# TensorE's order in odd bodies: y begins and the first state sum in front of the expert layer's fifth tile

## The chip, the cores and the metric
One core of one Trainium2 chip runs the whole program. The metric is the device time in microseconds, the median of several executions of the same kernel.

## The reference
Input x has 8 images of 96 channels and 64x64 pixels (4096 tokens an image). Two layers follow each other.

```python
# expert layer, tokens of 96 channels
gates = top-2 of 4 experts by router logits, softmax over the two
out += gates[e] * (gelu(tokens @ fc1_w[e].T + fc1_b[e]) @ fc2_w[e].T + fc2_b[e])   # 4 experts, 192 hidden
x2 = x + scale * out
# state-space layer on layernorm(x2), forward and reversed in time
xr, z = split(x_in @ W_in);  xr = silu(causal conv of 4 taps over time + conv_b)
dt = softplus(xr @ W_xproj[:, :6] @ W_dt + b_dt);  B, C = the other 2 x 16 columns of xr @ W_xproj
h = exp(dt * A) * h + (dt * x) * B        # 192 channels x 16 states, one step a token
y = sum over the 16 states of h * C;  y = (y + xr * D) * silu(z);  out = y @ W_out
result = (forward + reversed) * 0.5 + x2
```

All of it is float32.

## The kernel before, in words
An image's time is cut into 8 chunks of 512 tokens, and each direction walks over them: 16 *bodies* an image, 128 in all, numbered n. The bodies come in pairs, an even and an odd one: two copies of the same code with a few differences, so in each image four forward even, four forward odd, four reverse even and four reverse odd bodies. The last four pairs of an image are the reverse ones. The five engines each have a program of their own, written out by hand in their order, and meet by semaphores alone (a semaphore counts up; a wait stands before the instruction that needs it).

A body's recurrence is on VectorE: 192 channels x 16 states are 3072 rows, 24 tiles of 128 rows (NT), in six batches of four. Each tile is one scan over 512 tokens (`scan`, L1164), which reads exp(dt A) from one of three PSUM banks that ScalarE fills (`exp_dA`, L933) and the product dt x B in a slot of X (four slots of one batch each; the product is POOL's `times_b`, L1235, for batches 0 and 1, and VectorE's, L1148, for batches 2 to 5). POOL then multiplies a whole batch by C (`times_c`, L1245). TensorE adds the states up with `sum_states(n, s, par)` (L692), one for each batch s: four matmuls, each in float32 and so two records in the profile, into the bank of y. The sum's end also frees the slot of X.

The bank of y (`p_y`) is one, used twice in a body: the low half of the channels (two batches, s = 0 and 1) and then the high half (s = 2 to 5). `y_begin(low, n, f, par)` (L682 to L686) starts it. It waits until the half before has been read out (semaphore s_ev), multiplies xr by the diagonal of D (L683), and in reverse bodies adds the forward result that SyncE loaded (yb, L686). `y_begin(1, ...)` of body n so waits for the read-out of the *high* half of body n-1, whose last sum stands in front of it in body n. In forward direction ScalarE reads the half out (`evacuate`, L938), in reverse direction VectorE does (`gate_y`, L1169).

The expert layer of the next image fills in beside all that, a piece of 512 tokens for each pair of bodies. It has six hidden tiles of 128 rows: `hidden(m, pc, u)` (L623 to L626) is W1 times the tokens, `gelu` (L852) is ScalarE's, `gate_rows(m, ...)` (L633) spreads the gates over a tile, `gate_hidden` (L1126) multiplies on VectorE, `expert_out(m, ...)` (L641) is W2. Tiles 0 to 2 are made in the even body, tiles 3 to 5 in the odd one, and m counts from 0: `hidden(4)` is the fifth.

All of TensorE's other results go through three work banks (`p_w`, WB = 3), whose uses in a body are listed by hand in the order in which they come (`bank_uses`, L85). In an odd body bank 2 holds, one after another, D1 (dt of the low channels), H3, H5, G4, G5 and U1, and bank 1 holds D0 (dt of the high channels), H4, G3, the output and U0. A new use waits until the reader of the one before has given the bank back. For D1 and D0 that is ScalarE's `copy_dt` (L914), for the hidden tiles gelu. The order of TensorE's other uses of the banks is untouched by y and by the state sums, which have a bank of their own.

ScalarE's order is a list over i = 0 to 23, one entry for each scan: at i = 5 copy_dt of the low channels, at i = 8 copy_dt of the high ones and a copy of B (L921), at i = 9 in forward bodies `evacuate` of the high half, at i = 11 the gelus (with a table load in front and another behind), at i = 13 in forward bodies `evacuate` of the low half. VectorE has a like list: in reverse bodies `gate_y` of the high half at i = 9 and of the low half at i = 13; `gate_hidden` of tile 3 at i = 13, tile 4 at i = 14, tile 5 at i = 17 in odd bodies.

TensorE's odd body, up to the place in question, is in its order: `expert_out` of tiles 0 to 2, `hidden(3)`, the last state sum of the body before, `hidden(4)`, `y_begin(1)`, the sums of batches 0 and 1, `hidden(5)`, `gate_rows(3)` and `gate_rows(4)`, `y_begin(0)`, and on in L777 to L790.

Of the kernel before, what the change touches and what calls it, by code (L numbers as in the profile page):

```python
# [48 lines left out]
def slot(par, s):  # L49

    return (2 * par + s) % SLOTS
# [79 lines left out]
def piece_uses(j):  # L131

    return Uses(PRO_PIECE, [j * count(PRO_PIECE, i) for i in range(WB)])
# [66 lines left out]
def moe_mamba(nc, A):  # L200
# [3 lines left out]
    with ctx:  # L204
# [145 lines left out]
        def body_number(img, q, rev, odd):  # L350
            return img * BODIES + q * 2 + (NCH * rev + odd)

        def piece_number(img, q, rev):
            return NCH + img * NCH + q + (NCH // 2) * rev
# [5 lines left out]
        def finished(img, q, rev, odd):  # L360

            if rev:
                return img, chunk_of(q, rev, odd) + 1, img * NCH + q * 2 + odd - 1
            return img - 1, 0, img * NCH - 1

        def next_image(img):

            return (img + 1) % IMGS
# [213 lines left out]
        def _(pe):  # L582
# [22 lines left out]
            def begin(u, name):  # L605

                bank, at = u.at[name]
                pe.wait_ge(s_pf[bank], at + 1)
                return p_w[bank]

            def ready(u, name, last):
                last.then_inc(s_pr[u.at[name][0]], 1)


            def gates_transposed(image, j, u):
                out = begin(u, "GT")
                for s in range(4):
                    last = mm(out[0:3 * E, P * s:P * s + P],
                              g3[:, bass.ds(image * (PIX // P) + (j * 4 + s), 1), :].rearrange("p o e -> p (o e)"),
                              identb[:, :], start=True, stop=True)  # L620
                ready(u, "GT", last)

            def hidden(m, pc, u):  # L623
                if m == 0:
                    pe.wait_ge(s_xp, pc * 16 + 16)
                ready(u, f"H{m}", mm(begin(u, f"H{m}")[:, :], w1[:, P * m:P * m + P], xp[:, :], start=True, stop=True))  # L626

            def gate_rows(m, u, gt):

                if m == 0:  # L630
                    bank, at = gt.at["GT"]
                    pe.wait_ge(s_pf[bank], at + 2)
                ready(u, f"G{m}", mm(begin(u, f"G{m}")[:, :], gsel[:, m, :], gT[:, :], start=True, stop=True))  # L633

            def expert_out(m, u, gu):
                if m == 0:
                    mm(begin(u, "Y2")[0:C, :], ident[0:C, 0:C], xp[:, :], start=True, stop=False)
                if gu is not None:
                    bank, at = gu.at[f"G{m}"]
                    pe.wait_ge(s_pf[bank], at + 2)  # L640
                mm(p_w[u.at["Y2"][0]][0:C, :], w2[:, m, :], hid[:, m, :], start=False, stop=False)  # L641

            def expert_bias(u):
                for s in range(3):
                    last = mm(p_w[u.at["Y2"][0]][0:C, :], b2s[:, s, :], gT[:, :], start=False, stop=(s == 2))
                ready(u, "Y2", last)

            def ln_mean(u):

                ready(u, "MU", mm(begin(u, "MU")[0:C, :], centre[:, :], x2p[:, :], start=True, stop=True))  # L650

            def ln_var(pc, u):
                pe.wait_ge(s_sqr, pc + 1)
                ready(u, "VAR", mm(begin(u, "VAR")[0:C, :], mean[:, :], sq[:, :], start=True, stop=True))
# [25 lines left out]
            def y_begin(low, n, f, par):  # L680

                pe.wait_ge(s_ev, n * 2 + (2 if low else 3))  # L682
                mm(p_y[:, :], diag[low][:, :], xr[low][0:(P, DR)[low], par, :], start=True, stop=False, skip_group_check=True)  # L683
                if f is not None:
                    pe.wait_ge(s_yl[low], f * 16 + 16)
                    mm(p_y[:, :], ident[:, :], yb[:, low, :], start=False, stop=False, skip_group_check=True)  # L686

            def sum_states(n, s, par):

                pe.wait_ge(s_hc, n * NB + (s + 2))  # L690
                for j in range(BATCH):
                    last = mm(p_y[GRP * j:GRP * j + GRP, :], red[:, :], X[:, slot(par, s), j, :], start=False,  # L692
                              stop=(s in (LOW - 1, NB - 1)), skip_group_check=True)
                last.then_inc(s_sum, 1)

            def finish(u, n, f, par):

                pe.wait_ge(s_ev, n * 2 + 4)
                pe.wait_ge(s_xf, f * 16 + 16)
                out = begin(u, "OUT") if u is not None else p_b  # L700
                mm(out[0:C, :], ident[0:C, 0:C], xf[:, :], start=True, stop=False)
                mm(out[0:C, :], wo0[:, :], yr0[:, :], start=False, stop=False)
                last = mm(out[0:C, :], wo1[:, :], yr1[:, par, :], start=False, stop=True)
                if u is not None:
                    ready(u, "OUT", last)
                else:
                    last.then_inc(s_tail, 1)
# [14 lines left out]
            with pe.Fori(0, NCH - 1) as j:  # L722
                u = piece_uses(j)
# [15 lines left out]
            def body(img, q, rev, odd, head, last, before, p0, u, even, ahead):  # L739
                fin = before == 1  # L740
                n, pc = body_number(img, q, rev, odd), piece_number(img, q, rev)
                par, nxt, j = odd, 1 - odd, q + (NCH // 2) * rev
                nrev = (rev == 1) != (last and odd == 1)
                urev = (rev == 1) != last
                nimg = next_image(img)
                f = img * NCH + q * 2 + odd if rev else None
                windows = (img * (BODIES // 2) + q + ((NCH // 2) * rev + 2)) * 16

                if odd:
                    for m in range(3):  # L750
                        expert_out(m, u, even)
                    hidden(3, pc, u)
                else:

                    expert_out(5, u, None)
                    expert_bias(u)
                    ln_mean(u)
                if before is not None:
                    sum_states(n - 1, NB - 1, nxt)
                if odd:  # L760
                    hidden(4, pc, u)
                else:
                    ln_var(pc - 1, u)
                    hidden(0, pc, u)
                    hidden(1, pc, u)
                y_begin(1, n, f, par)
                if not odd:
                    gates_transposed(nimg, j, u)
                    hidden(2, pc, u)
                sum_states(n, 0, par)  # L770
                sum_states(n, 1, par)
                if odd:
                    hidden(5, pc, u)
                    gate_rows(3, u, even)
                    gate_rows(4, u, even)
                    y_begin(0, n, f, par)
                    if fin:  # L777
                        finish(u, n - 1, finished(img, q, rev, odd)[2], nxt)
                    gate_rows(5, u, even)
                    sum_states(n, 2, par)  # L780
                    pe.wait_ge(s_win[par], windows)
                    project(0, par, urev, u)
                    project(1, par, urev, u)
                    expert_out(3, u, u)
                    if nrev:
                        project_z(0, nxt, u)
                        project_z(1, nxt, u)
                    expert_out(4, u, u)
                    sum_states(n, 3, par)
                else:  # L790
                    if fin:
                        finish(u, n - 1, finished(img, q, rev, odd)[2], nxt)
                    gate_rows(0, u, even)
                    gate_rows(1, u, even)
                    y_begin(0, n, f, par)
                    gate_rows(2, u, even)
                    pe.wait_ge(s_win[par], windows)
                    project(0, par, urev, u)
                    sum_states(n, 2, par)
                    project(1, par, urev, u)  # L800
                    if nrev:
                        project_z(0, nxt, u)
                    sum_states(n, 3, par)
                    if nrev:
                        project_z(1, nxt, u)
                project_dt(par, u, ahead)
                sum_states(n, 4, par)
# [510 lines left out]
```

## Time and profile before

| what | us |
|---|---|
| median of 3 executions | 6504.09 |
| lowest and highest | 6497.11, 7755.59 |
| profiled execution | 6514.91 |
| its span, first to last instruction | 6513.1 |
| mean granted clock of TensorE in it | 0.822 of full speed |

The times of the timeline rows are from the span's start. A row of the timeline may merge several instructions (xN); the text in brackets behind it is the idle time of the engine before it and what ended that.

### The profile page before, as it was taken

The numbers are of one execution on the slowest core, as the hardware profiler recorded it, in microseconds if no ns is written. First come the engines' busy times: TensorE is split into PE (matmuls) and PEld (weight loads), VectorE is DVE, ScalarE is ACT, GpSimd is POOL, SyncE is SP. The second block draws the span as 40 slices with busy tenths as digits, with TensorE's granted clock in tenths as the row PEclk, the third lists the DMA queues.
The fourth block names the chain that finished last, engine by engine and source line by source line (L and its number), as shares of the span: only waits on it lengthen the run. The fifth ranks groups of instructions, "written<-read, shape, count | busy, mean of one in ns | idle before, by whom it ended". The sixth has DMA issues, their size and how long they took to land.

```text
span 6513.1 us, 68858 instructions
## 1 busy us (share of the span) xinstructions
PE 5198.4 (80%) x14285; PEld 1535.2 (24%) x14285; DVE 5462.6 (84%) x4732; ACT 4440.9 (68%) x6729; POOL 4843.2 (74%) x1869
## 2 busy tenths in 40 slices
PE   7868788877888788777888788877877788887787
PEld 6222222222222122222222222221222222222222
DVE  1149888898898978998898988889889988989887
ACT  0447767776777767777677767777677776777675
POOL 0038777787778878787777878888787877788777
PEclk9877788787987878887887779887788878887888
DMA  2046665666666665666666666666667665666665
GB/s 87 24 117 149 163 151 145 164 147 155 158 154 158 161 151 143 167 149 167 144 157 160 147 153 153 157 155 163 146 149 169 149 163 144 158 159 149 157 147 137
DMA packets 426416, 965.27 MB, mean 148 GB/s; under 512 B 56032, under 2 KB 56281, under 8 KB 393032
## 3 DMA queue, kind: packets, MB, share of 16 engines
q1 hardware_dynamic: 426056, 961.49, 61.4%
q14 instruction: 259, 2.12, 0.1%
q8 instruction: 101, 1.65, 0.1%
HBM read 777.18 MB, written 184.11 MB: 148 GB/s over the span
## 4 chain that ended last, share of the span: by engine, by line
PE 32%; DVE 29%; issue 21%; ACT 11%; DMA 3%; POOL 2%; SPq 1%; DVEq 1%; ACTq 1%; POOLq 0%; PEld 0%; PEldq 0%
DVE X L1164 17%; PE ps L662 8%; DVE X L1148 7%; PE ps L626 6%; PE ps L692 6%; ACT ps L933 4%; PE ps L683 4%; DVE ps L1136 2%; ACT L843 2%; DVE hid L1126 2%; PE ps L686 2%; PE ps L601 2%; PE ps L667 2%; DMA y_d<-yf 1%; POOL X L1235 1%
## 5 line engine op out<-in xcount | busy, mean ns | idle before, releaser
L1245 POOL TENSOR_TENSOR X<-X,cR 128x2048 f32<-128x2048 f32 x768 | 3473.7, 4523 | 61.9 <-POOL carry L1243 0.2
L1164 DVE TENSOR_TENSOR_SCAN X<-ps,carry,X 128x512 f32<-128x512 f32 x2688 | 3271.2, 1267 | 282.6 <-ACT ps L933 272.2
L933 ACT ACTIVATE ps<-hi,amat 128x512 f32<-128x512 f32 x2048 | 1383.6, 685 | 1233.4 <-DVE X L1164 1221.9
L1235 POOL TENSOR_TENSOR X<-lo,bR 128x2048 f32<-128x2048 f32 x258 | 1169.4, 4533 | 146.7 <-PE ps L692 80.6
L1148 DVE TENSOR_TENSOR X<-hi,ps 128x2048 f32<-128x2048 f32 x512 | 1160.4, 2266 | 0.0
L692 PE MATMUL ps<-X,red 128*32 128x512 f32 x6144 | 1060.8, 790 | 111.2 <-POOL X L1245 110.3
L662 PE MATMUL ps<-win,w_u 97*128 97x512 f32 (+1 forms) x2080 | 1087.9, 674 | 66.5 <-ACT xf L870 55.9
L626 PE MATMUL ps<-xp,w 96*128 96x512 f32 x864 | 663.1, 870 | 517.1 <-ACT S L914 465.4
L1243 POOL COPY carry<-X 128x4 f32<-128x4 f32 x768 | 143.8, 187 | 1118.7 <-DVE X L1164 1114.9
L933 ACT ACTIVATE ps<-lo,amat 128x512 f32<-128x512 f32 x1026 | 690.7, 677 | 84.2 <-DVE X L1164 52.1
L1126 DVE TENSOR_TENSOR hid<-ps,hid 128x512 f32<-128x512 f32 x432 | 291.7, 677 | 358.8 <-PE ps L633 358.6
L662 PEld LDWEIGHTS ps<-win,w_u 97*128 97x128 f32 (+1 forms) x2080 | 366.1, 187 | 771.9 <-issue 686.7
L683 PE MATMUL ps<-xr,dg 64*128 64x512 f32 (+1 forms) x512 | 412.2, 898 | 142.0 <-ACT yf L938 141.4
L1164 DVE TENSOR_TENSOR_SCAN X<-ps,X 128x512 f32<-128x512 f32 x384 | 444.7, 1205 | 86.5 <-ACT ps L933 68.1
L852 ACT ACTIVATE hid<-ps,b 128x512 f32<-128x512 f32 x432 | 275.8, 685 | 238.7 <-PE ps L626 236.6
L641 PE MATMUL ps<-hid,w 128*96 128x512 f32 x862 | 427.4, 609 | 3.8 <-issue 3.6
L626 PEld LDWEIGHTS ps<-xp,w 96*128 96x128 f32 x864 | 191.0, 259 | 932.9 <-ACT S L914 690.4
L692 PEld LDWEIGHTS ps<-X,red 128*32 128x32 f32 x6144 | 158.1, 127 | 869.6 <-issue 570.2
L843 ACT ACT_TABLE_LOAD x265 | 340.0, 1283 | 4.6
L1217 POOL TENSOR_TENSOR xnp<-xc,sq 96x512 f32<-96x512 f32 x71 | 89.9, 1266 | 331.2 <-ACT sq L878 331.2
L676 PE MATMUL ps<-xr,wd 128*96 128x512 f32 (+1 forms) x520 | 284.4, 629 | 60.6 <-ACT xr L883 33.3
L650 PE MATMUL ps<-x2p,centre 96*96 96x512 f32 x142 | 126.6, 990 | 249.4 <-ACT x2p L859 249.4
(111 smaller groups left out, 4653.8 us busy)
## 6 DMA issues: line engine op xcount, KB each, us to landing
hi<-hi_d SPq DMA_DIRECT2D x516, 512.0 KB, 8.5
lo<-lo_d SPq DMA_DIRECT2D x516, 256.0 KB, 4.5
bR<-bc_d SPq DMA_DIRECT2D x516, 256.0 KB, 7.3
cR<-bc_d SPq DMA_DIRECT2D x516, 256.0 KB, 10.2
hi_d<-S SPq DMA_DIRECT2D x258, 256.0 KB, 11.0
lo_d<-S SPq DMA_DIRECT2D x129, 256.0 KB, 2.0
y_d<-yf SPq DMA_DIRECT2D x128, 256.0 KB, 10.7
yb<-y_d SPq DMA_DIRECT2D x128, 256.0 KB, 3.6
```

Source lines behind the costliest of these rows:

```text
L626: ready(u, f"H{m}", mm(begin(u, f"H{m}")[:, :], w1[:, P * m:P * m + P], xp[:, :], start=True, stop=True))
L641: mm(p_w[u.at["Y2"][0]][0:C, :], w2[:, m, :], hid[:, m, :], start=False, stop=False)
L662: last = mm(out[0:m, :], w_u[:, t, a:a + m], win[:, par, at:at + CH], start=(t == 0), stop=(t == TAPS - 1))
L683: mm(p_y[:, :], diag[low][:, :], xr[low][0:(P, DR)[low], par, :], start=True, stop=False, skip_group_check=True)
L692: last = mm(p_y[GRP * j:GRP * j + GRP, :], red[:, :], X[:, slot(par, s), j, :], start=False, stop=(s in (LOW - 1, NB - 1)), skip_group_che ...
L843: nc.scalar.preload_act_table_set("natural_log_exp_and_others")
L933: A_(p_a[i % RING][:, :], dt, ACT.Exp, scale=amat[:, column(i):column(i) + 1]).then_inc(s_exp, 1)
L1126: free(u, f"G{m}", V.tensor_tensor(hid[:, m, :], begin(u, f"G{m}")[:, :], hid[:, m, :], ALU.mult))
L1148: V.tensor_tensor(X[:, slot(par, s), :, :], hi[:, par, HIGH:2 * HIGH, :], p_b[:, :].unsqueeze(1).to_broadcast([P, BATCH, CH]), ALU.mult).t ...
L1164: V.tensor_tensor_scan(h, a, h, 0.0 if head else carry[:, i:i + 1], ALU.mult, ALU.add).then_inc(s_scan, 1)
L1235: G.tensor_tensor(batch(par, s), lo[:, LOW:2 * LOW, :].unsqueeze(1).to_broadcast([P, 2, 2, CH]), quads(bR, par, s), ALU.mult).then_inc(s_b ...
L1245: G.tensor_tensor(batch(par, s), batch(par, s), quads(cR, par, s), ALU.mult).then_inc(s_hc, 1)
```

## The change
In TensorE's program for odd bodies, `hidden(4)` moves from in front of `y_begin(1)` to behind the sum of batch 0. Even bodies and the other engines' programs are not touched.

```diff
                 if before is not None:
                     sum_states(n - 1, NB - 1, nxt)
-                if odd:
-                    hidden(4, pc, u)
-                else:
+                if not odd:
                     ln_var(pc - 1, u)
                     hidden(0, pc, u)
                     hidden(1, pc, u)
                 y_begin(1, n, f, par)
                 if not odd:
                     gates_transposed(nimg, j, u)
                     hidden(2, pc, u)
                 sum_states(n, 0, par)
+                if odd:
+                    hidden(4, pc, u)
                 sum_states(n, 1, par)
                 if odd:
                     hidden(5, pc, u)
```

## Rows read from the trace of the kernel before
**Rows 1.** The page: busy us of the engines, and shares of the chain.
```profile
PE 5198.4 (80%) x14285; PEld 1535.2 (24%) x14285; DVE 5462.6 (84%) x4732; ACT 4440.9 (68%) x6729; POOL 4843.2 (74%) x1869
...
PE 32%; DVE 29%; issue 21%; ACT 11%; DMA 3%; POOL 2%; SPq 1%; DVEq 1%; ACTq 1%; POOLq 0%; PEld 0%; PEldq 0%
```
**Rows 2.** Waits of VectorE: waiter, releaser, us in total, times, longest us.
```profile
DVE hid L1126 <- PE ps L633: 358.6, 160, 16.4
DVE X L1164 <- ACT ps L933: 340.2, 113, 8.5
DVE yr L1169 <- PE ps L692: 136.8, 47, 11.3
```
**Rows 3.** Waits of TensorE.
```profile
PE ps L626 <- ACT S L914: 465.4, 175, 4.7
...
PE ps L683 <- ACT yf L938: 141.4, 68, 3.3
```
**Rows 4.** Timeline of TensorE in a forward odd body: start us, us, what.
```profile
2933.08 2.08 PE L626 MATMUL ps<-xp,w 96*128 96x512 f32 x2 [3.99 <-ACT S L914]
2935.09 2.07 PE L683 MATMUL ps<-xr,dg 64*128 64x512 f32 x2
2937.09 2.94 PE L692 MATMUL ps<-X,red 128*32 128x512 f32 x16
2939.96 1.13 PE L626 MATMUL ps<-xp,w 96*128 96x512 f32 x2
2941.02 0.38 PE L633 MATMUL ps<-gT,gsel 12*128 12x512 bf16 x1
```
**Rows 5.** Timeline of ScalarE in the same body.
```profile
2932.45 0.58 ACT L914 ACTIVATE S<-ps 128x512 f32<-128x512 f32 x1
...
2934.06 0.58 ACT L938 ACTIVATE yf<-ps 128x512 f32<-128x512 f32 x1
...
2937.36 1.26 ACT L852 ACTIVATE hid<-ps,b 128x512 f32<-128x512 f32 x2
2941.13 0.69 ACT L852 ACTIVATE hid<-ps,b 128x512 f32<-128x512 f32 x1 [2.51 <-PE ps L626]
```
**Rows 6.** Timeline of VectorE in the same body.
```profile
2941.44 0.69 DVE L1126 TENSOR_TENSOR hid<-ps,hid 128x512 f32<-128x512 f32 x1 [1.58 <-PE ps L633]
```
**Rows 7.** Timeline of TensorE in a reverse odd body.
```profile
3986.57 2.08 PE L626 MATMUL ps<-xp,w 96*128 96x512 f32 x2 [3.81 <-ACT S L914]
3988.58 2.07 PE L683 MATMUL ps<-xr,dg 64*128 64x512 f32 x2
3990.58 2.07 PE L686 MATMUL ps<-yb,ident 128*128 128x512 f32 x2
3992.58 2.56 PE L692 MATMUL ps<-X,red 128*32 128x512 f32 x16
```
**Rows 8.** Timeline of VectorE in the same reverse odd body.
```profile
3986.37 0.67 DVE L1169 TENSOR_TENSOR yr<-ps,sz 128x512 f32<-128x512 f32 x1
...
3995.22 0.69 DVE L1169 TENSOR_TENSOR yr<-ps,sz 128x512 f32<-128x512 f32 x1 [1.27 <-PE ps L692]
3996.55 0.69 DVE L1126 TENSOR_TENSOR hid<-ps,hid 128x512 f32<-128x512 f32 x1 [0.64 <-PE ps L633]
```
**Rows 9.** Windows, forward odd body: busy of PE, PEld, DVE, ACT, POOL; granted clock; DMA.
```profile
2933.10:2936.50 3.40, 3.40 (x4) 0.98 (x4) 3.40 (x3) 3.26 (x6) 3.40 (x1) 0.50 1.08 230
...
2939.30:2941.00 1.70, 1.70 (x10) 0.30 (x2) 0.56 (x1) 0.00 (x0) 1.70 (x1) 1.00 1.09 227
```
**Rows 10.** Timeline of TensorE in the first odd body: two state sums.
```profile
474.35 3.64 PE L692 MATMUL ps<-X,red 128*32 128x512 f32 x16
```
**Rows 11.** VectorE at the end of three reverse odd bodies, in time order.
```profile
1648.01 2.46 DVE L1164 TENSOR_TENSOR_SCAN X<-ps,carry,X 128x512 f32<-128x512 f32 x2 [6.29 <-ACT ps L933]
...
4018.55 2.46 DVE L1164 TENSOR_TENSOR_SCAN X<-ps,carry,X 128x512 f32<-128x512 f32 x2 [3.91 <-ACT ps L933]
...
5631.24 2.46 DVE L1164 TENSOR_TENSOR_SCAN X<-ps,carry,X 128x512 f32<-128x512 f32 x2 [6.36 <-ACT ps L933]
```

## The prediction
> **What bounds the kernel now.** I read the page's busy shares and its chain first. No engine is full: VectorE is busy 5462.6 us of 6513.1, TensorE 5198.4, and the chain that ended last is split between TensorE (32%), VectorE (29%) and issue (21%), so work passes from engine to engine and no stream simply runs on [rows 1]. Then the waits of VectorE: 358.6 us in 160 waits for the gate rows of the experts (L633), 340.2 us for ScalarE's exponentials (L933) and 136.8 us for the state sums (L692) [rows 2]. VectorE paces a body and gives time away where TensorE is late. TensorE itself waited 465.4 us in L626 (the expert layer's tiles) for ScalarE's copy of dt (L914), and 141.4 us in L683 (y begins) for ScalarE's evacuation of y (L938) [rows 3]. The change exchanges which of these two comes first, in half of the bodies.
>
> Then I read the timelines of two odd bodies, a forward and a reverse one. Forward: TensorE sits idle 3.99 us, starts the fifth tile (hidden(4)) at 2933.08, then y begins at 2935.09, the sums of states 0 and 1 follow at 2937.09, hidden(5) at 2939.96, and the gate rows of tile 3 (L633) at 2941.02 [rows 4]. There is no hole between 2933.08 and 2941.02: the five pieces are one chain of 7.94 us, and VectorE waits 1.58 us at its end, until 2941.44 [rows 6]. So whatever makes that chain begin later makes VectorE later. Reverse: the same, with a second matmul in y (L686); the chain begins at 3986.57 [rows 7], VectorE waits 1.27 us at 3995.22 for the sum of state 1 (L1169 reads the low half of y) and 0.64 us at 3996.55 for the gate rows [rows 8].
>
> **What the new order waits for.** y begins needs the bank of y to be free, that is the high half of the body before to have been read out. Who does that differs by direction, and this decides the case.
>
> Forward (32 of the 64 odd bodies; in each image four): ScalarE reads it out, in its own order after the copy of dt. The copy ends at 2932.45 + 0.58 = 2933.03, and hidden(4) starts 0.05 later; the evacuation (L938) ends at 2934.06 + 0.58 = 2934.64 [rows 4, 5]. Today this wait is covered: hidden(4) takes 2.0 us, to 2935.09, and y never sees it. After the change nothing stands in front of y, and y starts at 2934.69. The chain begins 2934.69 - 2933.08 = 1.61 us later, with exactly the same matmuls in it: two for the tile, two for y, sixteen for the two sums, two for hidden(5). A part of TensorE's order is exchanged; nothing is removed. What was cover (hidden(4) beside the evacuation) is gone.
>
> Reverse (the other 32): VectorE reads the high half (L1169) at 3986.37 for 0.67 us, to 3987.04 [rows 8]. y would start at 3987.09, hidden(4) started at 3986.57: 0.52 us later [rows 7]. The second input of y (yb) stood ready: L686 follows L683 without a hole.
>
> **What the exchange gives back.** y and the sum of state 0 come up to 0.4 us (2935.09 - 2934.69) plus nothing else earlier forward, and 1.5 us reverse (3988.58 - 3987.09). Who waits for them? The sum of state 0 frees a slot that VectorE writes two batches later (L1148), and in the list of VectorE's waits that line does not stand; and it lets SyncE issue one load of y in reverse that is needed only in the next body. The bank of y is read after the sum of state 1, which comes behind hidden(4) as before. So the gain is nothing. POOL is not waited for either: batch 0's product is finished before the sum starts now, and the sum would start at most 0.4 or 1.5 us earlier. SyncE's and POOL's programs are the same; SyncE's next wait on this stretch is hidden(5)'s, ahead of a load for the next body, hence covered by the rest of the body. The copies of dt come as now; hidden(4) just no longer waits for them.
>
> **What is queued behind y's wait.** On TensorE: sum 0, hidden(4), sum 1, hidden(5), gate rows. hidden(4)'s reader is ScalarE's gelu of tile 4. Its table load and gelu of tiles 3 and 4 ran from 2937.36 on, and the gelu of tile 5 then waited till 2941.13 for hidden(5) [rows 5]. After the change hidden(4) ends near 2934.69 + 2.0 + 1.8 + 2.0 = 2940.5 with slow matmuls, or about a microsecond less with fast ones; ScalarE's gelu of tile 4 moves there, still before hidden(5) is done. That delay is hidden behind the gelu of tile 5, which is late by the chain's delay in any case. So VectorE's added wait is that of the chain, not more.
>
> **The size of a delay depends on the clock.** In the forward body TensorE's granted clock is 0.50 (1.2 GHz) in 2933.1 to 2936.5 and 1.00 (2.4 GHz) in 2939.3 to 2941.0 [rows 9]: after the idle time it works at the low level for about six microseconds, then rises. A tile costs 2.0 us at the low level and 1.06 at the high one (2939.96 to 2941.02) [rows 4]. Three cases:
> - The rise stays at its moment. Then 1.61 us more of slow work falls behind it and costs half: 0.8 us forward and 0.26 reverse.
> - The rise moves with the start of the chain. Then everything shifts: 1.61 and 0.52.
> - The rise comes so late that the whole chain is slow: forward 2.0 (y) + 3.64 (two sums, [rows 10]) + 2.0 + 2.0 = 9.6 us from 2934.69, so the gate rows come at 2944.3 instead of 2941.02, 3.3 us late. Reverse, with the second matmul of y: 2.0 + 2.0 + 3.6 + 2.0 for the sum of state 1 and 2.0 for hidden(5), 11.6 us from 3987.09, so the gate rows come at 3998.7 and not near 3996.13 (0.42 before VectorE's 3996.55, the distance that the forward rows show): 2.6 late.
>
> I take the middle one: where the rise stands differs from body to body (in the first odd body the two sums took 3.64 us, all at the low level, and not 2.94 [rows 4, 10]), so over 64 bodies a chain that starts later should meet it later by about as much. The Trainium skill, in "TensorE: Matmul & The Clock Gate", Part 1, says that the low clock is the default and that activity releases it; the trace agrees (low after the 3.99 us of idle, high after some six of work). By that rule the rise moves with the start and the sum is the one below; with a rise that stays it would be half.
>
> **The sum.** 32 x 1.61 = 51.5 us forward, 32 x 0.52 = 16.6 us reverse, together 68 us. Does it stay on the path? VectorE has no slack after the gate rows: the work in front of the body's end (the copy that frees TensorE's bank, silu, the exponentials) is started by its scans, and ScalarE waits for these. So a body late in the middle ends late by the same. On the profiled execution's 6514.9 us this gives 6583; that execution stands 10.8 us above the median of 6504.1, so on the median 6572, 1.0% slower. A measurement of this kernel can tell about 2% (130 us) from no change, so this is "within 2%".
>
> **Rivals.**
> (A) *The rise moves by a whole low stretch in nearly all odd bodies.* 32 x 3.3 + 32 x 2.6 = 189 us: 6693, 2.9% slower. It decides (over 130 us) where the mean odd body loses over 2.03 us. For it: the idle time before the chain grows from 3.99 to 5.6 us forward, and in the first odd body the two sums ran slow throughout [rows 10]. Against: the reverse bodies' idle time grows by half a microsecond only, and a rise that already comes late can't be late again.
> (B) *The rise stays where it is.* 32 x 0.8 + 32 x 0.26 = 34 us: 6538. For it: chain and rise are not tied to each other exactly; against: the time at the low level follows TensorE's idle time, and that grows too.
> (C) *The shifted bodies meet the clock better, and the time is not above before.* The place: the projections at the end of reverse odd bodies. In 11 of the 32 (the first and the last shown) VectorE waits about 6.3 us at the end for the exponentials; in a body whose projections run at the high clock it waits 3.91 [rows 11]. If a shift rid all 11 of it, 11 x 2.4 = 27 us come back, and as much again would have to come from the even bodies to make up for 68, or with (B)'s 34 almost nothing more: 6538 - 27 = 6511, and 6495 with a few even bodies. It decides from where those stretches give back over 34 (B) or 68 us. For it: body lengths of one kind differ by microseconds with the clock; against: nothing in the change makes it go that way and not the other.
> (D) *Another wait already sets the chain* (the gelu, POOL's product): then nothing changes, 6504. Against: no idle time stands within the chain.
>
> **Chances.** Forecast (0 to 2% slower, chain shift): 0.61; (B) 0.14; (A) 0.13; (C) 0.10; (D) 0.02. The likeliest's own range, with clock luck of some 35 us either way, is 6535 to 6610; for 8 in 10 I take 6500 to 6650, which holds (B), most of (C) and a partial (A). Faster by over 2% would need all of (C) and more: 0.03. Slower by over 2%: (A), 0.13. Within: 0.84.
>
> **What would show it.** In the new profile TensorE's idle time before the chain in forward odd bodies should be about 5.6 us (3.99 + 1.61), released by ScalarE's L938 in L683; L626's wait for L914 should fall by about half (hidden(4) no longer waits) and L683's for L938 rise by some 32 x 5 us. In reverse L683 waits for VectorE's L1169. VectorE's wait for L633 rises by about 1.6 us in each forward odd body and its wait for L692 by 0.5 in each reverse one. ScalarE should wait for hidden(4) in L852. I'm wrong if VectorE's waits don't grow, if y starts before 1.6 us after the copy of dt, or if the granted clock's share changes so that even bodies gain or lose more than the odd ones.

## The result, and the profile after

| | before | after |
|---|---|---|
| median, us | 6500.6 (4 runs) | 6573.4 (4 runs) |
| profiled execution: span, us | 6513.1 | 6571.1 |
| mean granted clock of TensorE | 0.822 | 0.819 |
| ratio | | 1.0118, 95% interval 1.0098 to 1.0138 |

1.2% slower. The forecast was 6572 us. The total is right. The wait that was forecast came in every odd body, but the total is made of other parts than the ones that were added up, as shown below. One of the four executions before, of 7755.6 us, was in a slower state and is left out of the ratio, which stands for 76 us; the profiled execution before was 18 us above the 6497.1 us that is the median of the other three, so the two traces differ by only 58 us.

The page of the kernel after, busy us of the engines and shares of the chain: the same work, on the same engines, in a longer span.

```profile
PE 5200.7 (79%) x14285; PEld 1518.4 (23%) x14285; DVE 5463.5 (83%) x4732; ACT 4450.0 (68%) x6729; POOL 4845.0 (74%) x1869
...
PE 32%; DVE 29%; issue 21%; ACT 12%; DMA 2%; DVEq 1%; SPq 1%; POOL 1%; ACTq 1%; POOLq 0%
```

Waits of VectorE after (us in total, times, longest): the gate rows cost it 48 us more than in [rows 2], 44 of them in forward odd bodies; the state sum 23 more, all of it and more in reverse even bodies (37 us), while in reverse odd ones that wait became 14 us shorter; the exponentials 25 less.

```profile
DVE hid L1126 <- PE ps L633: 407.0, 161, 16.4
DVE X L1164 <- ACT ps L933: 315.7, 115, 8.4
DVE yr L1169 <- PE ps L692: 160.1, 54, 11.0
```

Waits of TensorE after: what L626 waited for the copy of dt in [rows 3] (465.4 us) went down to 251.0, and L683 waits 318.8 us (141.4 before) for ScalarE's read-out and 121.3 for VectorE's. The wait was exchanged, and the idle time in front of the chain became longer.

```profile
PE ps L683 <- ACT yf L938: 318.8, 103, 5.6
PE ps L626 <- ACT S L914: 251.0, 108, 4.6
...
PE ps L683 <- DVE yr L1169: 121.3, 33, 4.4
```

Timeline of TensorE, the forward odd body of [rows 4]:

```profile
2966.98 2.07 PE L683 MATMUL ps<-xr,dg 64*128 64x512 f32 x2 [5.50 <-ACT yf L938]
2968.98 1.93 PE L692 MATMUL ps<-X,red 128*32 128x512 f32 x8
2970.85 2.08 PE L626 MATMUL ps<-xp,w 96*128 96x512 f32 x2
2972.85 1.08 PE L692 MATMUL ps<-X,red 128*32 128x512 f32 x8
2973.86 1.13 PE L626 MATMUL ps<-xp,w 96*128 96x512 f32 x2
2974.92 0.38 PE L633 MATMUL ps<-gT,gsel 12*128 12x512 bf16 x1
```

The chain of five pieces lasts from 2966.98 to 2974.92, 7.94 us, as long as before to the hundredth. What changed is the idle time ahead of it, 5.50 and not 3.99, ended by the read-out (L938) instead of the copy of dt. ScalarE in the same body:

```profile
2964.74 0.58 ACT L914 ACTIVATE S<-ps 128x512 f32<-128x512 f32 x1
...
2966.35 0.58 ACT L938 ACTIVATE yf<-ps 128x512 f32<-128x512 f32 x1
...
2972.96 0.69 ACT L852 ACTIVATE hid<-ps,b 128x512 f32<-128x512 f32 x1 [2.63 <-PE ps L626]
```

The read-out ends 1.61 us behind the copy (2966.93 and 2965.32), and the gelu of tile 4 now waits 2.63 us for hidden(4), which hurts nobody. VectorE, in the same body, waits 3.20 us where it waited 1.58 [rows 6]: 1.62 more.

```profile
2975.34 0.69 DVE L1126 TENSOR_TENSOR hid<-ps,hid 128x512 f32<-128x512 f32 x1 [3.20 <-PE ps L633]
```

Timeline of TensorE in a reverse odd body after the change, and then VectorE's. The chain starts behind VectorE's read-out and not behind the copy of dt [rows 7, 8]:

```profile
4021.25 2.07 PE L683 MATMUL ps<-xr,dg 64*128 64x512 f32 x2 [3.91 <-DVE yr L1169]
...
4030.48 0.39 PE L633 MATMUL ps<-gT,gsel 12*128 12x512 bf16 x1
```
```profile
4029.56 0.69 DVE L1169 TENSOR_TENSOR yr<-ps,sz 128x512 f32<-128x512 f32 x1 [1.45 <-PE ps L692]
```

**Where the 58 us of the profiled spans lie.** Every 24th scan in the order of time begins a body. Cut there and added up, the bodies give this (us; the mean body in brackets, 32 of each kind):

| | before | after | difference |
|---|---|---|---|
| forward odd | (47.19) | (48.23) | +33 |
| forward even | (44.77) | (45.37) | +19 |
| reverse odd | (49.63) | (48.70) | -30 |
| reverse even | (48.48) | (49.62) | +37 |
| forward half | 2942.7 | 2995.3 | +52.6 |
| reverse half | 3139.5 | 3146.2 | +6.7 |

The forward half is 52.6 us longer (51.5 forecast), but a third of that stands in even bodies. In a forward odd body the chain starts on the mean 1.61 us later, counted from the body's first scan, as forecast; it is itself 0.25 us shorter, so the gate rows come 1.36 us later, and VectorE's wait for the exponentials at the body's end is 0.3 us shorter, so the body is 1.0 us longer. In the reverse half the bodies that hold the change became *shorter* and those that don't became longer: in a reverse odd body the chain starts 0.52 us later, as forecast, but is 0.94 us shorter on the mean (8.97 and not 9.91), so the gate rows come 0.42 us *earlier*. There is no idle time in these chains; of their mean length 8.0 us were at the low clock before and 5.8 after (forward 7.1 and 6.4). What makes the clock rise sooner in the chain no run settles. Over both halves the odd bodies, which hold the change, are 3 us longer in sum, and the even ones 56 us.

The even bodies' code is untouched, and there the granted clock is what differs. Two reverse even bodies of the kernel after, of one image, each up to VectorE's read-out of the low half of y (timeline of VectorE; the first took 45.0 us in all, the second 50.5):

```profile
3983.05 0.67 DVE L1169 TENSOR_TENSOR yr<-ps,sz 128x512 f32<-128x512 f32 x1
...
4082.66 0.69 DVE L1169 TENSOR_TENSOR yr<-ps,sz 128x512 f32<-128x512 f32 x1 [5.44 <-PE ps L692]
```

And the windows of these bodies (us, busy of PE, PEld, DVE, ACT, POOL, then the granted clock): in the first it rises before y begins, in the second it stays at 0.50 for 20 us, from before y begins to just before VectorE's read-out of its low half.

```profile
3973.50:3986.00 12.50, 10.42 (x38) 2.83 (x37) 11.42 (x10) 11.38 (x17) 9.74 (x5) 1.00 1.03 231
4062.00:4082.00 20.00, 19.03 (x42) 4.58 (x42) 15.18 (x13) 14.04 (x23) 14.85 (x6) 0.50 0.87 204
```

The first body of each reverse half is long in every trace (over 53 us). Leaving these out, 24 reverse even bodies remain. Of these 6 were long (over 46 us) before and 13 after; their time over 45 us adds up to 29 and 65 us. That is nearly all of the +37. In all traces of this case together, the bodies of this kind that took 45 us had at most 7 us at the low clock, and those of 49 us or more had 17 to 20 us. The -30 of the odd bodies has two parts: 17 us less of waiting for the exponentials (of the eleven waits of 6.3 us at the end [rows 11] none is left after the change, and fourteen are of about 4.7), and 14 us less of waiting for the state sum, as the shorter chain gives it.

### The profile page after: what moved, and what is told of

It reads as the page before. It is cut to its first block, busy times and chain, and to the rows that moved or that the text cites. A ratio compares the mean times of both kernels' runs of the same rounds, so it can differ in the third digit from the quotient of the medians.

```text
span 6571.1 us, 68858 instructions
## 1 busy us (share of the span) xinstructions
PE 5200.7 (79%) x14285; PEld 1518.4 (23%) x14285; DVE 5463.5 (83%) x4732; ACT 4450.0 (68%) x6729; POOL 4845.0 (74%) x1869
## 4 chain that ended last, share of the span: by engine, by line
PE 32%; DVE 29%; issue 21%; ACT 12%; DMA 2%; DVEq 1%; SPq 1%; POOL 1%; ACTq 1%; POOLq 0%
DVE X L1164 17%; PE ps L662 8%; DVE X L1148 7%; PE ps L626 6%; PE ps L692 5%; ACT ps L933 4%; PE ps L683 4%; DVE ps L1136 2%; PE ps L686 2%; PE ps L601 2%; DVE hid L1126 2%; PE ps L667 2%; ACT L843 2%; DMA y_d<-yf 1%; PE ps L641 1%
## 5 line engine op out<-in xcount | busy, mean ns | idle before, releaser
L662 PE MATMUL ps<-win,w_u 97*128 97x512 f32 (+1 forms) x2080 | 1073.3, 666 | 65.6 <-ACT xf L870 55.9
L626 PE MATMUL ps<-xp,w 96*128 96x512 f32 x864 | 658.5, 866 | 299.6 <-ACT S L914 251.0
L683 PE MATMUL ps<-xr,dg 64*128 64x512 f32 (+1 forms) x512 | 424.9, 924 | 440.1 <-ACT yf L938 318.8
L626 PEld LDWEIGHTS ps<-xp,w 96*128 96x128 f32 x864 | 190.5, 258 | 701.2 <-ACT S L914 378.9
```

Of the source, the lines that this page charges most:

```text
L662: last = mm(out[0:m, :], w_u[:, t, a:a + m], win[:, par, at:at + CH], start=(t == 0), stop=(t == TAPS - 1))
```

## The experiments

Theory 1: the chain in an odd body begins when y may begin, and each body pays that delay. Theory 2: most of the time comes from where the clock's low stretches fall. Ratios are to the kernel before, on the same chip. The first four runs shared one chip, the next four (e5, e8, e6, e9) a second and the last four a third, so between these groups the ratios compare better than the microseconds. The kernel before itself spread from 6483.6 to 6525.6 us in 29 executions on the first chip; a difference of some 20 us that stands in one trace alone is not told from that.

**Forward bodies alone.**

```diff
+                if odd and rev:
+                    hidden(4, pc, u)
                 if not odd:
                     ln_var(pc - 1, u)
...
                 sum_states(n, 0, par)
-                if odd:
+                if odd and not rev:
                     hidden(4, pc, u)
```

> hidden(4) is moved in forward odd bodies alone (32 of 64), reverse ones keep the old order. Theory 1 (the chain begins with a later wait, 1.61 us a forward body): 44 to 52 us above before, near 0.7% slower. Theory 2 (the clock's low stretches fall elsewhere, and most of the 73 us is theirs): the number is not near 50 us; it would be as much as the full change or next to nothing, and even bodies, whose code is untouched, hold the greater part of it.

6549.9 us against 6498.6, ratio 1.0076 (1.0057 to 1.0095): +51 us, Theory 1's number. In its trace the forward half is 2990.9 us (+48, of it 39 in odd bodies and 9 in even ones) and the reverse half, with the code of before, 3122.2 (-17). None of its 24 reverse even bodies was long.

**Reverse bodies alone**, the same edit with the directions exchanged.

> hidden(4) is moved in reverse odd bodies alone. Theory 1: 0.52 us in each of 32 bodies, 8 to 17 us above before, 0.1 to 0.3% slower. Theory 2: the reverse odd bodies come out shorter than before (as in the trace after, 48.7 us against 49.6), and the reverse even bodies longer, so the sum may be anything from 30 us faster to 40 us slower.

6509.3 us, ratio 1.0014 (0.9999 to 1.0029): +11 us, which the interval does not tell from nothing. Both theories gave numbers that hold it. As Theory 2 had it, the reverse odd bodies are shorter (48.66 us) and the even ones longer (49.59). So the two directions add up within their intervals (51 + 11 = 62, of the 73 of the whole), but the reverse sum is one of larger terms of both signs. The trace is of the slowest of the twelve executions, 6537.9 us, and in it the forward half, with the code of before, is 20 us longer (2962.6), 17 of them in even bodies: about what the changed kernel's forward even bodies lost (19). So those 19 can't be put down to the forward change.

**The tile right behind y, ahead of the first sum.**

```diff
-                sum_states(n, 0, par)
                 if odd:
                     hidden(4, pc, u)
+                sum_states(n, 0, par)
```

> hidden(4) stands right behind y begins and in front of the first state sum, in all odd bodies. The first wait of the chain is the same as after the change. Theory 1: the place of the sum costs nothing, so the time is that of the changed kernel within 10 us (about 6573). Theory 2: the same work in the same time leaves the clock alone as well, so also about 6573. A rival, that the early sum itself does harm or good: it would differ from the changed kernel by more than 20 us.

6494.6 us, ratio 0.9985 (0.997 to 1.0): 79 us under the changed kernel, as fast as before. Both theories missed; what came is the rival's number. Its forward body, timeline of TensorE:

```profile
2931.32 2.07 PE L683 MATMUL ps<-xr,dg 64*128 64x512 f32 x2 [5.49 <-ACT yf L938]
2933.32 2.07 PE L626 MATMUL ps<-xp,w 96*128 96x512 f32 x2
2935.33 2.88 PE L692 MATMUL ps<-X,red 128*32 128x512 f32 x16
2938.14 1.12 PE L626 MATMUL ps<-xp,w 96*128 96x512 f32 x2
2939.20 0.38 PE L633 MATMUL ps<-gT,gsel 12*128 12x512 bf16 x1
```

The chain is 7.88 us long behind the same wait, and its forward half takes 2988.9 us: the forward cost is there, less 6 us. Nearly all of the gain is in the reverse half, 3074.6 us and not 3146.2. There the mean odd body is 0.3 us shorter and the mean even body 1.9, and only 2 of 24 even bodies are long (8.5 us over 45 in sum, against 65). So with another place of the tile, which in an odd body is worth tenths of a us, the even bodies met the clock otherwise. Why this order meets it well is not settled: no run held the clock's stretches fixed while the order changed.

**The read-out ahead of the copy of dt** (changed order, forward odd bodies).

```diff
                     if i == 8:
+                        if before == 0 and odd:
+                            evacuate(n - 1, 0, ...)
                         copy_dt(0, u, n + 1)
...
                     if i == 9:
-                        if before == 0:
+                        if before == 0 and not odd:
```

> The changed order, and in forward odd bodies ScalarE's read-out of the high half of y stands in front of its copy of dt (high), 1.6 us earlier; nothing is left out. Theory 1: the forward chain begins at its old moment or some 0.05 us before it, the forward cost is gone and only the reverse one is left: 0 to 20 us above before (6500 to 6520). Theory 2: the time stays near that of the changed kernel or jumps by another amount, since the low stretches are set by the whole body.

6491.8 us, ratio 0.9982 (0.9967 to 0.9997), 8 us below the range of Theory 1, by the reverse half. Its forward body, timeline of TensorE and then ScalarE's:

```profile
2923.51 2.07 PE L683 MATMUL ps<-xr,dg 64*128 64x512 f32 x2 [4.00 <-ACT yf L938]
```
```profile
2922.88 0.58 ACT L938 ACTIVATE yf<-ps 128x512 f32<-128x512 f32 x1
2923.35 0.59 ACT L914 ACTIVATE S<-ps 128x512 f32<-128x512 f32 x1
```

The idle time before the chain is 4.00 us, as before the change. The forward half is 2943.0 us, that of before to 0.3 us (odd bodies -4, even ones +4): with y's wait back at its old end, the forward cost is gone. That settles what delays the forward odd bodies. The reverse half is 3116.1 us, with exactly the code that took 3146.2 in the changed kernel. In e1 untouched reverse code moved by 17 us, which is within the spread of the kernel before. That a half's time depends on how it is entered is the likely reading, and not shown.

**The read-out in idle time** (ahead of the exponential of tile 10).

```diff
                 for i in range(NT):
+                    if i == 8 and before == 0 and odd:
+                        evacuate(n - 1, 0, ...)
                     if i + LEAD < NT:
...
                     if i == 9:
-                        if before == 0:
+                        if before == 0 and not (odd):
```

> The changed order, and in forward odd bodies ScalarE's read-out of the high half of y stands ahead of its exponential of tile 10, in the 4 us in which ScalarE waits for VectorE. y then begins some 3 us before the copy of dt has ended. Theory (the first wait of the chain sets VectorE's wait for the gate rows): the forward chain is y in idle time, then the sums and hidden(4); VectorE's wait of 2 us a forward odd body goes, 32 x 2 = 65 us below before, about 6435. Rival (the chain ends with hidden(5) and POOL's product of batch 1 anyway): no better than 6490.

6493.4 us, ratio 0.997 (0.9958 to 0.9982): 14 us below before and not 65: the rival's number. Timeline of TensorE in its forward body:

```profile
2918.72 1.12 PE L683 MATMUL ps<-xr,dg 64*128 64x512 f32 x2 [0.72 <-ACT yf L938]
2921.69 1.94 PE L692 MATMUL ps<-X,red 128*32 128x512 f32 x8 [1.84 <-POOL X L1247]
2923.55 1.83 PE L626 MATMUL ps<-xp,w 96*128 96x512 f32 x2
2926.43 1.07 PE L692 MATMUL ps<-X,red 128*32 128x512 f32 x8 [1.04 <-POOL X L1247]
```

y lies in the idle time, and then both sums wait for POOL's products: what is late next is POOL. VectorE's wait in front of the gate rows fell from 2.05 us before the change to 1.05 us a body, half of what was expected; in this one it is nothing.

**The old order with that read-out**, the edit of e5 alone on the kernel before.

> The order of before, with the same early read-out of y as in e5. hidden(4) stands in front of y and waits for the copy of dt, so TensorE can't use the bank of y earlier. Theory: no gain, within 10 us of before (6500). Rival (the read-out of y, not TensorE's order, is what matters): as fast as e5.

6507.4 us, ratio 1.0001 (0.9992 to 1.001): no gain, as expected. hidden(4) holds the queue until the copy of dt is done, so an earlier bank of y is of no use. In the forward half the new order has a value (14 us, e5), but only together with an early read-out.

**Both directions early**: e5, and in reverse odd bodies VectorE's read-out two scans earlier.

```diff
-                    if i == 9 and fin:
+                    if i == 9 and fin and not odd:
                         gate_y(n - 1, False, nxt)
...
                         times_b(n, i // 4 - 1, par)
+                    if i == 7 and fin and odd:
+                        gate_y(n - 1, False, nxt)
                     scan(n, i, rev, par, head)
```

> e5, and in reverse odd bodies VectorE reads out the high half of y two scans earlier (ahead of scan 7). y's two matmuls, 4 us at the low clock, then fall into TensorE's idle time. Theory: VectorE's waits for the state sum and the gate rows (1.2 + 0.7 us a reverse odd body) go, another 30 to 60 us below e5, about 6385. Rival (the reverse half is set by where the clock's low stretches fall): anything from 20 us above e5 to 100 below.

6387.6 us, ratio 0.9812 (0.98 to 0.9825), 120 us below before: the fastest of all, and faster than both kernels of the study. "About 6385" came, but by luck: it was counted from an e5 of 6435. Against the e5 that was measured the step is 106 us, more than the theory or its rival had. By the traces, reverse odd bodies gave 62 us of it, reverse even ones 27 and the forward half, whose code is that of e5, 25. The old order with both read-outs early was not run, so what the new order adds in the reverse half stays open. Timeline of TensorE in a reverse odd body, and then VectorE's:

```profile
3914.83 2.07 PE L683 MATMUL ps<-xr,dg 64*128 64x512 f32 x2 [1.29 <-DVE yr L1171]
3916.83 2.07 PE L686 MATMUL ps<-yb,ident 128*128 128x512 f32 x2
3918.83 1.94 PE L692 MATMUL ps<-X,red 128*32 128x512 f32 x8
```
```profile
3923.95 0.66 DVE L1171 TENSOR_TENSOR yr<-ps,sz 128x512 f32<-128x512 f32 x1
3924.84 0.69 DVE L1128 TENSOR_TENSOR hid<-ps,hid 128x512 f32<-128x512 f32 x1 [0.23 <-PE ps L633]
```

In the reverse body VectorE has no wait for the sum and 0.23 us for the gate rows, where it had 1.27 and 0.64 [rows 8].

**One more instruction in the reverse half.** VectorE fills an unused 128x256 buffer in each reverse even body of the changed kernel (0.27 us each, 8.7 us in all).

```diff
                 for i in range(NT):
+                    if i == 22 and rev and not odd:
+                        V.memset(spare[:, :], 0.0)
```

> The changed kernel, and VectorE has one more instruction to do in each reverse even body (a fill of 128x256, a few tenths of a us, 32 times). Theory (a delay on VectorE's path is paid in full): 5 to 15 us above the changed kernel, all of it in the reverse half. Rival (the reverse half is set by the clock's phase, which a small shift turns over): the reverse half moves by more than 20 us, in either direction, downward too.

6568.4 us, ratio 1.0095 (1.0082 to 1.0108): 5 us under the changed kernel, or 15 by the ratios, whose intervals overlap. Neither side's number came: no full payment, no jump. It tells nothing apart.

**TensorE kept busy** in the idle stretches of odd bodies (changed kernel; the results of the filler are read by nobody).

```diff
+            def busy(k):
+                for _ in range(k):
+                    mm(p_w[0][96:128, :], identb[:, 0:32], g3[:, 0:43, :].rearrange("p b e -> p (b e)")[:, 0:CH], start=True, stop=True, skip_group_check=True)
...
+                    busy(12)
                     hidden(3, pc, u)
...
+                if odd:
+                    busy(16)
                 if not odd:
                     ln_var(pc - 1, u)
```

> The changed kernel, and TensorE gets filler in both idle stretches of odd bodies: 12 short bf16 matmuls ahead of hidden(3) and 16 ahead of y, into rows of a bank that nobody reads. All work is kept. Theory 1 with the clock (y still waits for the read-out, 1.6 us after the copy of dt, but the chain behind it then runs at the high level): VectorE's wait for the gate rows in forward odd bodies falls from 3.4 us to near nothing and that for the sum in reverse ones too, 100 to 180 us below the changed kernel, 6390 to 6470. Rival (filler delays more than the clock gives, or doesn't raise it): not below 6550.

6435.5 us, ratio 0.9908 (0.9884 to 0.9932): 138 us under the changed kernel, with more work in it, as the theory had it. By the traces the forward half is 80 us shorter than in the changed kernel and the reverse half 40: its odd bodies 54 shorter, its even ones, without filler, 14 longer. Timeline of TensorE in the same forward body:

```profile
2913.97 1.12 PE L687 MATMUL ps<-xr,dg 64*128 64x512 f32 x2 [2.90 <-ACT yf L945]
...
2919.12 0.39 PE L633 MATMUL ps<-gT,gsel 12*128 12x512 bf16 x1
```

Its granted clock over 20 us of that body is 1.00, against 0.66 for the same piece of the changed kernel (windows; the clock is the third number from the end):

```profile
2901.00:2921.00 20.00, 15.25 (x65) 4.60 (x63) 19.48 (x18) 14.34 (x23) 17.58 (x9) 1.00 0.71 169
```
```profile
2954.00:2974.00 20.00, 11.10 (x34) 2.15 (x33) 18.05 (x16) 12.70 (x21) 17.56 (x9) 0.66 0.70 166
```

The chain from y to the gate rows is 5.15 us at the high level and was 7.94: the low level costs 2.8 us of it, more than the 1.6 of the later start. VectorE's wait fell to 0.42 us there, and to 1.2 us on the mean of the forward odd bodies, from 3.4 in the changed kernel.

**All bodies early**: e6 with the same in even bodies (read-outs two places earlier, hidden(1) behind y begins).

> e6, and the same in even bodies: the high half of y is read out in ScalarE's or VectorE's list two places earlier, and y begins ahead of hidden(1), which waits for the copy of dt there. Theory: VectorE's waits for the gate rows (3.1 us a forward even body, 1.9 a reverse one) and for the sum (1.5 us) shrink, 40 to 100 us below e6, 6290 to 6350. Rival (in even bodies another chain, the expert layer's end and the layernorm, sets those waits): within 20 us of e6.

6432.5 us, ratio 0.9897 (0.988 to 0.9914): 45 us above e6 (55 by the ratios). Missed on both sides. Its forward half is 8 us longer than e6's, its reverse half 47: the mean reverse even body is 50.0 us (48.5 in e6), with 15.8 us at the low clock and not 11.7. That the clock does it is read from this, not shown.

**The same with the filler.**

> e10 with the filler of e12. Theory: y's work in the idle stretch and a high clock behind it leave VectorE no wait in the middle of odd bodies; some 30 to 80 us below e10. Rival (with y in the idle time the clock has nothing left to give there, and filler stands in the way of the early y): no faster than e10, or slower.

6399.1 us, ratio 0.9849 (0.9836 to 0.9862): 33 us below e10, as expected, but 12 above e6 (24 by the ratios), which has no filler.

**The changed kernel once more.**

> The changed kernel once more, unaltered, beside the others on one chip: 6560 to 6585, and its two traces show how far the reverse halves differ with nothing changed: over 15 us if the clock's phase is drawn anew by each run, under 5 if not.

6577.5 us, ratio 1.0122 (1.0106 to 1.0137). Its profiled halves are 3001.7 and 3153.3 us, 6 and 7 above those of the first trace, and 14 of its 24 reverse even bodies are long (13 in the first). So in these two traces this kernel's pattern of long bodies comes again within some 7 us; the 30 us between the equal reverse code of e4 and of the changed kernel, and the 72 of e3, are larger than that.

**What holds across the traces.** Difference to the trace before, us, all 32 bodies of a kind:

| trace | forward odd | forward even | reverse odd | reverse even |
|---|---|---|---|---|
| after | +33 | +19 | -30 | +37 |
| e16, the same | +43 | +16 | -30 | +44 |
| e1, forward alone | +39 | +9 | +12 | -29 |
| e2, reverse alone | +3 | +17 | -31 | +36 |
| e3, tile before the sum | +31 | +16 | -40 | -25 |
| e4, forward wait put back | -4 | +4 | -28 | +4 |
| e8, old order | -5 | -4 | -3 | -1 |

In these traces two columns follow the edit: where the late wait stands in forward bodies the odd ones lose 31 to 43 us, and else they move by 5 at most; where the new order stands in reverse bodies the odd ones *gain* 28 to 40. The even columns do not follow it: the forward ones lose 17 in e2 with forward code of before, the reverse ones move from -29 to +44.

## Why the prediction was right, and where it was not

The number came, the change of waits behind it came, and the sum between the two did not.

- *The exchange of waits.* Right, and shown both ways: the chain began after 5.50 us of idle time (forecast 5.6), released by L938; reverse by L1169 (4021.25, 0.05 us behind the read-out's end). In e4 the wait's end was moved back, and the forward half came back with it, to 0.3 us.
- *Forward, 51.5 us.* Measured 52.6 in the halves and 51 in e1, but not as 32 times 1.61. That "a body late in the middle ends late by the same" is the step that was too strong: the gate rows came 1.36 us later (the rise of the clock did not follow the start in every body), the wait for the exponentials at the end took 0.3 back, and the odd bodies lost 33 us. The other 19 stand in even bodies, where e2 shows 17 without the forward change. That the sum met 51.5 is in part luck.
- *Reverse, 16.6 us.* This step failed. Measured 6.7 in the halves, 11 in e2 (not clear of nothing), but not as 32 times half a us: the odd bodies gained 30 (28 to 40 in the traces above with the new order in reverse), and the even ones lost 37. "Everything shifts" held for the start of the chain (0.52 us later) and not for its end (0.42 us earlier): the chain ran on the mean 0.94 us shorter, with 5.8 us at the low clock where it had 8.0, so the rise of the clock did not move along with its start here. Rival (C) had the place of the gain right (all eleven waits of over 6 us went), and missed that the even bodies would pay as much.
- *"So the gain is nothing", and the chain's start alone sets the cost.* The forward body shown bears this out (7.94 us both times), e3 doesn't for the whole kernel: the same start, another place for the tile in the chain, 79 us less. The forecast had no term for that. That 6572 met 6573 is therefore in large part luck. The mechanism that was worked out is shown for the 31 to 43 us of the forward odd bodies; the rest is a balance of larger terms, most of them in bodies whose code was not changed, and of the 73 us some 15 stand in no trace, as the profiled execution before was a slow one of its kind.
- *The cases for the clock.* The chain's rise moving along with its start was the likeliest case, and in the body shown it is exact (7.94 us both times). The rule drawn from the Trainium skill ("TensorE: Matmul & The Clock Gate", Part 1: the low clock is the default, activity releases it) agrees with e12, in which filler in the idle time kept the clock at 1.00. What the prediction made of it, that the rise moves along with the chain's start, agrees with the body shown and not with the reverse odd bodies. Rival (A), a whole low stretch more in nearly every body, did not come in odd bodies; in even ones something like it did.
- *The signs to look for.* VectorE's wait for the gate rows rose by 48 us (1.4 a forward odd body), its wait for sums by 23. The forecast 0.5 a reverse odd body is not seen: there the mean wait for the sum fell from 1.61 to 1.19 us. And one of its own signs of being wrong came true: the even bodies lost more than the odd ones (56 us and 3 over both halves).

## What to carry to other kernels

When an in-order engine has two waits in a row, put first the one that ends first, and look whether the work in front covers the second: here 2.0 us of tile covered 1.6 us of read-out. A reordering that looks idle-saving pays only when the resource it asks for is made free earlier too: in the forward half the order alone cost some 50 us, the early read-out alone gave nothing (e8), and the two together gave 14 (e5). In a loop whose engine falls to the low clock in its idle time, judge a change by kinds of bodies, since untouched bodies may move by as much as the edited ones.

## What the runs showed of the hardware

Code that was not changed took from 45.0 to 51 us a body: 45 where TensorE stood at 1.2 GHz for at most 7 us of it, 49 or more where it did for 17 to 20. A shift of at most 1.6 us in other bodies went with another number of long ones among 24 (0 in e1, 2 in e3, 6 before, 13 and 14 in two traces of the changed kernel). And 28 useless matmuls in the idle time of every second body made the changed kernel 138 us faster.
